# Two-layer transformer block: maxima per half of the heads, layer 1's mask on TensorE, half of layer 0's low parts on GpSimd, and a new order on every engine

### What does this kernel compute?

```python
def reference(x, ...):
    x = x + attn0(layernorm(x))   # 16 heads of 16, rope, scores / sqrt(16), causal softmax, @ wo
    x = x + ffn0(layernorm(x))    # gate, up = split(x @ w_gate_up.T); (silu(gate) * up) @ w_down.T, inner 1024
    x = x + attn1(layernorm(x))   # biases, rope; q of 16 heads in groups of 4 on 4 k/v heads, summed scores
    x = x + moe1(layernorm(x))    # 8 experts of 176, the best 2 by score, softmax of the two scores
    return x

# attn1's scores: qg = q.reshape(B, 4, 4, T, 16); einsum("bhgnd,bhsd->bhns", qg, k) / sqrt(16)
# moe1: y += w[..., e] * ((silu(x @ W1[e].T) * (x @ W2[e].T)) @ W3[e].T) for each of the 8 experts
```

### What was edited?

What each part does:

- Attention 0's maxima are split in a high and a low part by VectorE before the transposes, and transposed in two halves of the heads (`v_split`, `pe_mT`, `act_m`): the first half when six of the twelve units of row maxima are there. Before, one transpose per sequence came after all twelve, and the low part was taken from its result (`v_m`).
- Attention 1's causal mask is laid on the transposed scores by TensorE (`pe_masks_t`), and GpSimd's `p_causal` is gone from layer 1.
- In `pe_up`, `pe_down`, `pe_out` and `pe_scores` the passes with the low part of the moving data come last, and only they wait for it; the 12 products of width 8 in `pe_scores` become 8 (4 of width 16, 4 of width 8). `pe_xT` and `pe_oT` go tile by tile, each with its own wait.
- In feed-forward 0, GpSimd makes the low part of every second piece (0, 2, 4, 6); VectorE made all.
- Smaller: `v_on` of layer 1 takes one reciprocal and one product in place of two each, `v_rank` works on both tiles at once, and weights, inputs and output lie in DRAM so that one load reads one block.
- The order of the stages, their banks and the `keep_busy` calls are new on every engine: 14, 3, 2, 3, 2, 13 and 5 filler matmuls before, 14, 6, 4, 2 and 7 after.

The core of the diff; the rest are further lines of the engines' orders, and the smaller parts named above:

```diff
@@ -230,9 +230,9 @@
 
 
         def pe_xT(pe, S, s, bank):
-            pe.wait_ge(S.xn, NT * s + NT)
-            for c in range(NC):
-                for j in range(NT):
+            for j in range(NT):
+                pe.wait_ge(S.xn, NT * s + j + 1)
+                for c in range(NC):
                     mm = pe.transpose(ps[bank][:, c * T + j * P:c * T + (j + 1) * P],
                                       xn[:, NT * s + j, c * P:(c + 1) * P], ident[:, :])
             mm.then_inc(S.xT_ps, 1)
...
@@ -362,6 +356,15 @@
                         o = ps[bank][:, 0:n * P].rearrange("p (h k) -> p h k", h=n)
                     pe.matmul(o, identb[:, :], maskb.rearrange("p (o n) -> p o n", o=1).to_broadcast([P, n, P]), start=True, stop=False, skip_group_check=True)
 
+            def pe_masks_t(pe, s, p, *banks):
+
+                for half, bank in enumerate(banks):
+                    g, kind, heads = A.unit(2 * p + half)
+                    n = len(heads)
+                    o = ps[bank][:, 0:n * (T if kind == "A" else P)].rearrange("p (h k) -> p h k", h=n)[:, :, 0:P]
+                    pe.matmul(o, maskb[:, :], identb.rearrange("p (o n) -> p o n", o=1).to_broadcast([P, n, P]),
+                              start=True, stop=False, skip_group_check=True)
+
             def pe_rows(pe, s, p, *banks):
 
...
@@ -379,16 +382,17 @@
                         if m == n - 1:
                             mm.then_inc(S.rows_ps[half], 1)
 
-            def pe_mT(pe, s, bank):
-                pe.wait_ge(S.row_max, s * U + U)
+            def pe_mT(pe, s, G, bank):
+                pe.wait_ge(S.max_split, 2 * (2 * s + G if L == 0 else s) + 2)
                 for j in range(NT):
-                    mm = pe.transpose(ps[bank][0:MAXES, j * P:(j + 1) * P], R.negm[:, s, j, :], ident[:, :])
+                    mm = pe.transpose(ps[bank][:, j * P:(j + 1) * P], R.negr[:, j, :].bitcast(F32), ident[:, :])
                 mm.then_inc(S.maxT_ps, 1)
 
             def pe_main(pe, s, p, *banks):
 
-                if p == 0:
-                    pe.wait_ge(S.maxT_lo, s + 1)
+                G = p // 3 if L == 0 else s
+                if p == 0 or p == 3 and L == 0:
+                    pe.wait_ge(S.maxT_hi, (2 * s + G if L == 0 else s) + 1)
                 units = [A.unit(2 * p + half) for half in range(2)]
                 n = len(units[0][2])
                 for m in range(n):
...
@@ -401,16 +405,20 @@
                             o = ps[bank][:, m * width:(m + 1) * width]
                             if part_ == 0:
                                 pe.matmul(o, K[s][b:b + SLOT, sl, keys], Q[s][b:b + SLOT, sl, queries],
-                                          start=True, stop=False)
+                                          start=(L == 0), stop=False, skip_group_check=True)
                             else:
                                 mm = pe.matmul(o, pick[b:b + SLOT, pos:pos + 1].to_broadcast([SLOT, P]),
-                                               R.mT[b:b + SLOT, s, queries], start=False, stop=True)
+                                               R.mT[b:b + SLOT, G, queries], start=False, stop=True,
+                                               skip_group_check=True)
                                 if m == n - 1:
                                     mm.then_inc(S.main_ps[half], 1)
 
             def pe_av(pe, s, g, bank):
                 pg = A.prob_buffer(s, g)
-                pe.wait_ge(S.masked, s * NG + g + 1)
+                if L == 0:
+                    pe.wait_ge(S.masked, s * NG + g + 1)
+                else:
+                    pe.wait_ge(S.exps, A.done(s, g))
                 if g == 0:
                     pe.wait_ge(S.v_sb, s + 1)
                 c0 = (g % 2) * T
...
@@ -499,9 +514,12 @@
                 cp = nc.scalar.copy(dst, src) if engine == "act" else nc.vector.tensor_copy(dst, src)
                 cp.then_inc((S.q_sb, S.k_sb)[b], 1)
 
-            def act_m(act, s, bank):
-                act.wait_ge(S.maxT_ps, s + 1)
-                nc.scalar.copy(R.mT[0:MAXES, s, :], ps[bank][0:MAXES, 0:T]).then_inc(S.maxT_hi, 1)
+            def act_m(act, s, G, bank):
+                act.wait_ge(S.maxT_ps, (2 * s + G if L == 0 else s) + 1)
+                if L == 0 and s:
+                    for main_done in S.main_ps:
+                        act.wait_ge(main_done, 3 * G + 3)
+                nc.scalar.copy(R.mT[:, s if L else G, :], ps[bank][:, 0:T]).then_inc(S.maxT_hi, 1)
 
             def act_exp(act, s, u, bank):
                 g, kind, heads = A.unit(u)
...
@@ -568,15 +586,31 @@
                                         .rearrange("p (h k) -> p h k", h=n),
                                         axis=AX.X, op=ALU.max, negate=True).then_inc(S.row_max, 1)
 
-            def v_m(dve, s, bank):
-                dve.wait_ge(S.maxT_hi, s + 1)
-                for r in range(0, A.SP, SLOT):
-                    lo = nc.vector.tensor_tensor(R.mT[r + 32:r + 32 + H, s, :], ps[bank][r:r + H, 0:T],
-                                                 R.mT[r:r + H, s, :].bitcast(F32), ALU.subtract)
-                lo.then_inc(S.maxT_lo, 1)
+            def v_split(dve, s, G):
+
+                q, c0, n = (2 * s + G, 8 * G, 8) if L == 0 else (s, 0, H)
+                dve.wait_ge(S.row_max, s * U + (6 * G + 6 if L == 0 else U))
+                if q:
+                    dve.wait_ge(S.maxT_ps, q)
+                parts = R.negr[:, :, :].rearrange("p j (a r) -> p j a r", r=SLOT)
+                hi, lo = (parts[:, :, :, r + c0:r + c0 + n] for r in (0, 32))
+                src = R.negm[:, s, :, :].rearrange("p j (a r) -> p j a r", r=HEADS0)[:, :, 0:5:4, c0:c0 + n]
+                nc.vector.tensor_copy(hi, src).then_inc(S.max_split, 1)
...
@@ -661,20 +695,23 @@
             S.wT_lo = sem(f"f{L}_wT_lo")
             S.w_bcast = sem(f"f{L}_w_bcast")
             S.NM, S.HH = NM, HH
-            NGATE = 9
+            NGATE = 10
 
 
 
             def pe_scores(pe, s, bank):
-                pe.wait_ge(S.xT_lo, s + 1)
-                for j in range(NT):
-                    o = ps[bank][:, j * NEXP:(j + 1) * NEXP]
-                    for c in range(NC):
-                        hi, lo = (t[:, s, c * T + j * P:c * T + (j + 1) * P] for t in (xT_hi, xT_lo))
-                        gh, gl = (w[:, c * E + 12 * HD:c * E + 12 * HD + NEXP] for w in (wat_hi, wat_lo))
-                        pe.matmul(o, hi, gh, start=(c == 0), stop=False)
-                        pe.matmul(o, hi, gl, start=False, stop=False)
-                        mm = pe.matmul(o, lo, gh, start=False, stop=(c == NC - 1))
+                for part_ in range(2):
+                    pe.wait_ge((S.xT_hi, S.xT_lo)[part_], s + 1)
+                    for j in range(NT):
+                        o = ps[bank][:, j * 2 * NEXP:(j + 1) * 2 * NEXP].rearrange("p (a e) -> p a e", a=2)
+                        for c in range(NC):
+                            xs = (xT_hi, xT_lo)[part_][:, s, c * T + j * P:c * T + (j + 1) * P]
+                            g = wat[:, :, c * E + 12 * HD:c * E + 12 * HD + NEXP]
+                            if part_ == 0:
+                                pe.matmul(o, xs, g, start=(j == 0 and c == 0), stop=False, skip_group_check=True)
+                            else:
+                                mm = pe.matmul(o[:, 0, :], xs, g[:, 0, :], start=False,
+                                               stop=(j == NT - 1 and c == NC - 1), skip_group_check=True)
                 mm.then_inc(S.scores_ps, 1)
 
             def pe_wT(pe, s, bank):
...
@@ -750,18 +787,19 @@
             def pe_up(pe, s, m, n, bank):
 
                 if m == 0 and n == 0:
-                    pe.wait_ge(S.xT_lo, s + 1)
+                    pe.wait_ge(S.xT_hi, s + 1)
                 if s == 0 and n == 0:
                     pe.wait_ge(wf.lo, first + m + 1)
                 slot = slot_of(first + m)
                 o = ps[bank][:, n * T:(n + 1) * T]
-                for c in range(NC):
-                    c0 = (n * NC + c) * P
-                    wh, wl = (w[:, slot, c0:c0 + P] for w in (wff_hi, wff_lo))
-                    xh, xl = (t[:, s, c * T:(c + 1) * T] for t in (xT_hi, xT_lo))
-                    pe.matmul(o, wh, xh, start=(c == 0), stop=False)
-                    pe.matmul(o, wh, xl, start=False, stop=False)
-                    mm = pe.matmul(o, wl, xh, start=False, stop=(c == NC - 1))
+                for x_part, w_part in ((0, 0), (0, 1), (1, 0)):
+                    if m == 0 and n == 0 and x_part:
+                        pe.wait_ge(S.xT_lo, s + 1)
+                    for c in range(NC):
+                        c0 = (n * NC + c) * P
+                        mm = pe.matmul(o, (wff_hi, wff_lo)[w_part][:, slot, c0:c0 + P],
+                                       (xT_hi, xT_lo)[x_part][:, s, c * T:(c + 1) * T],
+                                       start=(x_part + w_part + c == 0), stop=(x_part == 1 and c == NC - 1))
```

(323 more changed lines are left out.)

1080 lines of the change are left out of this document (452 added, 628 removed).

### What did one profiled run look like?

How to read it: one execution, slowest core, us unless ns; L and a number is a source line. 1 busy time by engine, 2 the same in 40 slices (tenths; PEclk the granted TensorE clock), 3 DMA queues, 4 the chain that set the end, 5 groups by cost and what they waited for, 6 DMA issues and landing times.

```text
span 184.8 us, 3968 instructions; the slowest of 8 cores (182.0 to 184.8 us)
## 1 busy us (share of the span) xinstructions
PE 169.8 (92%) x1496; PEld 149.1 (81%) x1496; DVE 127.9 (69%) x307; ACT 88.8 (48%) x199; POOL 79.9 (43%) x87
## 2 busy tenths in 40 slices
PE   7449998999999799979999999999899999999992
PEld 2139986777677599879999975888789999999991
DVE  0367999993644359986888578788844877784571
ACT  2041697999479546251554740263763131333430
POOL 8201037395977966300134247030677531333440
PEclk9957999999999999999999999999999999999998
DMA  4794001150093053500030222002000000010001
GB/s 98 128 357 160 0 4 20 67 170 5 4 298 117 2 174 92 163 4 0 0 83 10 81 86 83 6 8 78 4 0 0 4 0 2 4 57 0 4 0 57
DMA packets 5082, 11.21 MB, mean 61 GB/s; under 512 B 516, under 2 KB 1736, under 8 KB 5064
## 3 DMA queue, kind: packets, MB, share of 16 engines
q1 hardware_dynamic: 4920, 10.25, 19.0%
q0 software_dynamic: 144, 0.72, 1.2%
HBM read 10.44 MB, written 0.52 MB: 59 GB/s over the span
## 4 chain that ended last, share of the span: by engine, by line
PE 66%; DVE 16%; issue 5%; DMA 4%; ACT 3%; POOL 3%; POOLq 0%; SPq 0%; DVEq 0%; ACTq 0%
PE bank L762 7%; PE bank L763 6%; PE bank L764 6%; PE bank L332 4%; DMA prob<-w_at 4%; PE bank L349 4%; PE bank L832 4%; PE bank L183 4%; PE bank L834 4%; PE bank L833 4%; PE bank L421 3%; PE bank L236 3%; PE bank L377 3%; PE bank L403 2%; PE bank L338 2%
## 5 line engine op out<-in xcount | busy, mean ns | idle before, releaser
L268 POOL TENSOR_TENSOR wff_lo<-wstage,wff_hi 128x768 fp32r<-128x768 f32 x19 | 35.1, 1855 | 24.6 <-ACT wff_hi L264 24.6
L762 PE MATMUL bank<-xT_hi,wff_hi 128*128 128x256 f32 x152 | 44.2, 291 | 0.0
L763 PE MATMUL bank<-xT_lo,wff_hi 128*128 128x256 f32 x152 | 42.8, 282 | 0.0
L764 PE MATMUL bank<-xT_hi,wff_lo 128*128 128x256 f32 x152 | 42.7, 281 | 0.0
L820 POOL TENSOR_TENSOR h_lo<-late,h_hi 128x256 fp32r<-128x256 f32 x22 | 16.1, 737 | 31.1 <-ACT h_hi L797 31.1
L762 PEld LDWEIGHTS bank<-xT_hi,wff_hi 128*128 128x128 f32 x152 | 28.6, 188 | 0.6 <-issue 0.2
L763 PEld LDWEIGHTS bank<-xT_lo,wff_hi 128*128 128x128 f32 x152 | 28.7, 189 | 0.0
L764 PEld LDWEIGHTS bank<-xT_hi,wff_lo 128*128 128x128 f32 x152 | 28.6, 188 | 0.0
L797 ACT CAST h_hi<-late 128x256 fp32r<-128x256 f32 x38 | 15.1, 406 | 25.5 <-DVE late L815 18.6
L788 ACT ACTIVATE late<-bank 128x256 f32<-128x256 f32 x38 | 14.0, 382 | 18.6 <-PE bank L764 18.5
L832 PE MATMUL bank<-wff_hi,h_hi 128*128 128x256 f32 x76 | 22.3, 293 | 0.4 <-POOL h_lo L820 0.3
(11 more groups left out here) (125 smaller groups left out, 351.2 us busy)
## 6 DMA issues: line engine op xcount, KB each, us to landing
wstage<-w_moe SPq DMA_DIRECT2D x11, 384.0 KB, 3.1
wstage<-w_ff SPq DMA_DIRECT2D x8, 384.0 KB, 3.5
prob<-w_at SPq DMA_DIRECT2D x4, 256.0 KB, 8.5
sel<-c_sel POOLq DMA_DIRECT2D x1, 704.0 KB, 5.9
x_res<-x_in SPq DMA_DIRECT2D x2, 256.0 KB, 6.3
out<-x_res SPq DMA_DIRECT2D x2, 256.0 KB, 2.1
late<-wq SPq DMA_DIRECT2D x1, 256.0 KB
consts<-c_all SPq DMA_DIRECT2D x1, 200.0 KB, 5.2
```

Of the source, the lines that this page charges most:

```text
L268: nc.gpsimd.tensor_tensor(wff_lo[:, slot_of(n), :], wstage[:, n % STAGES, :], wff_hi[:, slot_of(n), :].bitcast(F32), ALU.subtract).then_in ...
L762: pe.matmul(o, wh, xh, start=(c == 0), stop=False)
L763: pe.matmul(o, wh, xl, start=False, stop=False)
L764: mm = pe.matmul(o, wl, xh, start=False, stop=(c == NC - 1))
```

### How long did it take before?

| | before |
|---|---|
| median of 3 runs | 186.82 us (186.33 to 186.87) |
| the profiled execution | 186.55 us |
| its span, slowest core (all: 182.0 to 184.8) | 184.8 us |
| TensorE busy | 169.8 us (92%) |
| VectorE busy | 127.9 us (69%) |
| ScalarE busy | 88.8 us (48%) |
| GpSimd busy | 79.9 us (43%) |

### Did it help?

The kernel now needs 1.2% more time.

The changed kernel takes 189.07 us (median of 4 runs, 188.93 to 189.34) against 186.84 us (186.33 to 187.02): a ratio of 1.0115, 95% interval 1.009 to 1.0141. It is 1.2% slower, where 182.0 us was forecast, and lies above the range. The profiled execution took 189.01 us. Ratios leave out launches in which some cores of one die had a lower clock and a longer span, so they can differ a little from the quotient of two medians.

The account below looks back on a forecast made before the run. The prediction took TensorE to bound the kernel and summed -2.4 - 1.2 + 0.9 - 1.4 - 1.2 + 0.5 = -4.8 us, from 186.8 to 182.0 us, with a range of 178.8 to 185.6 us.

Parts of the forecast that it names:

- TensorE bounds the kernel; only idle time and filler can be won: Whole kernel: TensorE is busy 169.8 of 184.8 us, so re-ordering pays only where it idles or runs filler.
- Cutting 18 fillers behind layer 0 to 7 and dropping 5 in the attention, 3.6 us less: Filler matmuls at 0.22 us each: 2.4 us less behind layer 0's end, 1.2 us less in layer 0's attention.
- The start, charged with 0.9 us: Start of the kernel: 7 more fillers, four following a transpose that waited anyway, cost 0.9 us more.
- Half of the gaps ahead of the layer norms' transposes, 1.4 us: Gaps of 1.30 us (60 to 65) and 1.44 us (75 to 80): tile-wise transposes, later low parts, POOL's share save 1.4 us.
- A shorter chain of mask and maxima in layer 1, 1.2 us less: Layer 1's attention: the mask and maxima chain gets shorter, which removes 1.2 us of small gaps.
- The sum of new products on TensorE, 0.5 us: TensorE: 8 more mask products, 4 more transposes, 8 fewer score products; 4 x 0.114 = 0.5 us more.
- The strongest way to end slower: Layer 0's attention: new fixed order makes TensorE wait 6 us more than fillers give back; about 188.5 us; slower: chance 0.08.

### Why the forecast of a faster kernel was wrong

**The main cause.** The change moved VectorE's split of layer 1's maxima from PSUM to on-chip memory (SBUF), right under GpSimd's subtractions of weights, which take 1.85 us each and read SBUF too. The change list names this split for the first attention alone, but it covers both. VectorE's two instructions for 16 elements took up to 1.73 us each where they take 0.17 us alone. Behind them TensorE idled for 1.6 and 2.6 us, once per sequence. After such a stop its granted clock fell from 2.4 to 1.2 GHz for up to 7 us on some of the eight cores, and the slowest core sets the time. Starting GpSimd's subtractions after the splits, with nothing else changed, took the kernel from 189.07 to 179.23 us. Filling the stops with idle matmuls, which keeps the delay and saves the clock, gave 183.15 us. So of the 9.8 us the clock is 5.9 and the delay itself 3.9. Without the collision the change is worth 7.6 us (186.84 to 179.23), more than the 4.8 us forecast.

**TensorE bounds the kernel; only idle time and filler can be won: right for the idle time, but busy time moved too.** With the two stops gone the spans were 176.4 to 178.0 us, where before they were 182.0 to 184.8. But TensorE of the slowest core was busy for 172.1 us in place of 169.8 with 8 fewer instructions, as a part of them ran at the lower clock.

**Cutting 18 fillers behind layer 0 to 7 and dropping 5 in the attention, 3.6 us less: not measured by itself.** The clock kept 1.00 there in both profiles, and its dents lie before and after that place. With the fillers out and idle matmuls in the two stops alone, the clock stayed at 1.00 until 170 us, so taking the fillers out did not cost it.

**The start, charged with 0.9 us: wrong in sign.** The forecast counted the 7 added fillers, at a price that it did not work out, and passed over the new layout in DRAM, which the change has as a smaller item. With the layout alone the kernel before took 183.94 us, against 186.81 us measured beside it. On core 0 the loads ran at 279 in place of 178 GB/s from 5 to 10 us, the first weights landed 2.3 us earlier, and the span fell by 2.1 us, with the clock as before. On six of the other seven cores less time passed at 1.2 GHz too. In the changed kernel the first transposes start at 6.9 us, where the slowest core before had them at 11.7 us.

**Half of the gaps ahead of the layer norms' transposes, 1.4 us: right in kind, too small in size.** The two waits meant, 1.42 and 1.44 us, became 0.89 us in all: 2.0 us less. TensorE's waits for the normalised input as a whole fell from 7.8 to 2.4 us, as one of 4.9 us in the start became two of 0.7 and 0.8. With start, fillers and gaps together the slowest core ended feed-forward 0 of sequence 0 at 80.3 us, 5.8 us ahead of before (86.1).

**A shorter chain of mask and maxima in layer 1, 1.2 us less: this is the step that failed.** From that point to the last residual of the attentions the slowest core took 67.6 us (80.3 to 147.9) where it had taken 58.5 (86.1 to 144.6), 9.1 us more: all of the lead and 3.3 us beyond it. A core that kept its clock took 61.6 us for it (79.9 to 141.5), and with GpSimd's subtractions held back the slowest core took 57.6 us (80.9 to 138.5): 6.0 us by the clock, 4.0 by the delay, and with both gone 0.9 us less than before, although 2.4 us of fillers were taken out of this stretch too. The forecast counted steps of the chain and read no durations for them; the 1.2 us stood on no row. It took for granted that a subtraction costs the same wherever its operands lie. With layer 1's split read from the bank again, and GpSimd as busy as ever, VectorE's subtractions took 0.42 us each and the cores at full clock ran 177.1 to 178.5 us.

The trace before held the warning (slowest core; ns, min/median/max):

```profile
L820 DVE TENSOR_TENSOR h_lo<-late,h_hi x16: 411/418/2054, 68.6 to 109.3; 128x256 fp32r<-128x256 f32 x16
L574 DVE TENSOR_TENSOR maxT<-bank,maxT x8: 414/419/425, 38.5 to 131.7; 16x256 fp32r<-16x256 f32 x4, 4x256 fp32r<-4x256 f32 x4
```

The first are the low parts of layer 0, subtractions of two SBUF tiles, with a mean of 668 ns and a maximum of 2054 ns. The second are the maxima's subtractions from the bank, 414 to 425 ns in all 8 calls; at 131.3 us two of them ran in 0.85 us inside a weight subtraction of GpSimd of 1.84 us. The mean was quoted and its spread not asked for.

The Trainium skill, page SBUF — State Buffer, section Who interferes with whom, says that a VectorE instruction with two inputs in SBUF contends with a GpSimd instruction that reads SBUF, that a copy or cast in a mode which uses both of its ports does too, and that whoever comes second stands still until the first is done. The traces agree: both the cast and the subtraction ended with a GpSimd subtraction (at 132.2 and 134.0 us, GpSimd's at 132.1 and 133.9), and the one with an input in the bank ran at 0.42 us inside them. That the cast ran in such a mode is inferred from its delay of up to 1.56 us; no trace shows the mode.

**The sum of new products on TensorE, 0.5 us: too small to be seen** beside the rest.

**The strongest way to end slower** named waits of TensorE for VectorE, which is what came, but in layer 0's attention and for another reason, the new order. In layer 0 one such wait of 0.98 us came; the two large ones came in layer 1, and TensorE's order was not at fault, as the run with GpSimd's subtractions held back kept it and took 179.23 us. That the forecast of this case, about 188.5 us, lies near the measured 189.07 us is luck. Nor does it follow from its own condition: waits of 6 us more than the 3.6 us of fillers, with the other terms of the sum, come to 191.6 us.

**The clock was left out of the forecast's sum.** Up to 92 us every core of the changed kernel showed 1.00 throughout; after the first stop the slowest core, core 2, passed 17 and 11 TensorE instructions in two stretches of 2 us in which core 0, without the loss, passed 25 and 28. Each of its two dents lost about 3.4 us of full clock (for the first, clocks of 0.82, 0.50, 0.50, 0.50 and 0.98 in stretches of 2 us: 2 x (0.18 + 0.50 + 0.50 + 0.50 + 0.02)), and the core ended 5.8 us behind core 0, which had run level with it until then, and 6.4 us behind the fastest, core 5. The Trainium skill, page TensorE: Matmul & The Clock Gate, section HAM oscillation — how this bites in real kernels, counts the extra time as half of the time at the lower clock; the trace agrees within a microsecond (6.8 us reckoned, 5.8 and 6.4 measured).

### What carries over to other kernels?

Before an operand is moved from a bank to on-chip memory, or an operation from one engine to another, look at what GpSimd does at that moment: a tiny VectorE instruction on the way to TensorE can take the length of GpSimd's longest one, and min, median and max of a group show that where its mean does not. On a kernel of many cores read the span and the clock of each core first: a stop of 2 us on the way to TensorE may cost more in clock than in waiting (5.9 against 3.9 us here), and the slowest core is one that pays it: in all five launches on record of the changed kernel its mean clock was 0.960 or 0.961. Idle matmuls in the stop are a quick test of which of the two it is, and holding back the engine that nobody waits for was the better cure (179.23 against 183.15 us).

### What was not expected of the hardware?

- A stop of TensorE of about 1.6 us in a stretch that is otherwise busy was enough for the clock to fall on core 2, while core 0 kept it after the same stop and also after 2.6 us. With GpSimd's subtractions held back, a stop of 1.58 us from 8.8 to 10.4 us left the clock at 1.00 on the slowest core, so the length of the stop alone did not decide it.
- Loads of 256 KB in rows of 2 KB per partition that lie one behind the other in DRAM, in place of rows spaced apart, with the target in one run too, moved 279 in place of 178 GB/s between 5 and 10 us (core 0); from 10 to 15 us it was 280 in place of 339. The kernel's DMA packets fell from 5082 to 4698. Which of the two sides brings it was not tried.
